# Attention scores of a field-pair tower: two quads or three in one TensorE batch

## The edit

From the second tile on, the scores come in batches of three slots (`SCORED = 3`), with a shorter one where a tile, or the cut at slot 20 of the last tile, ends; the first tile keeps two. A tile of 32 slots thus has 11 batches and not 16. A batch follows the split matmuls of the slot behind its last one, as before. `fm` keeps four buffers (`HELD = 4`). The semaphore of the scores now counts slots and not batches. Where the buffer for the next slot's direct relu comes free only in the batch behind this slot, ScalarE does that relu behind this slot's split relus.

```diff
+SCORED = 3
+HELD = 4
...
+        def score_batches():
+
+            ends = (SLOTS0,) + tuple(begin(t) for t in range(2, TILES)) + (begin(TILES - 1) + CUT, ALL)
+            first, out = 0, []
+            for end in ends:
+                n = 2 if end == SLOTS0 else SCORED
+                out += [(f, min(f + n, end)) for f in range(first, end, n)]
+                first = end
+            return out
+
+        batches = score_batches()
+        batch_behind = {end: (first, end) for first, end in batches}
+
+        def held(n):
+
+            return max(n - HELD + 1, 0)
+
+        def scored_behind(n):
+
+            return next(end for first, end in batches if n < end)
...
             def relu_x(n):
                 act.wait_ge(s_xmm, n + 1)
-                wait(act, s_scores, batches_done(n - 4))
+                wait(act, s_scores, held(n))
                 relu(n, 0, XBANKS, 0, shape(n).xb).then_inc(s_relux, 1)
...
             for n in range(ALL):
                 t, k = place(n)
+                late = n + 1 >= HELD and n + 1 < ALL and scored_behind(n + 1 - HELD) == n
                 if n + 1 < ALL:
                     high_part(n + 1)
-                    relu_x(n + 1)
+                    if not late:
+                        relu_x(n + 1)
...
                 relu_y(n)
+                if late:
+                    relu_x(n + 1)
...
-                last.then_inc(s_scores, 1)
+                    last.then_inc(s_scores, 1)
...
                 split(n)
-                if n % 2 == 0 and n > 0:
-                    score(n // 2 - 1)
-            score(ALL // 2 - 1)
+                if n in batch_behind:
+                    score(range(*batch_behind[n]))
+            score(range(*batch_behind[ALL]))
```

More of the change, by code:

```diff
@@ L126, in field_attention_tower @@
         low = sb("low", [128, 2, SPLIT_COLS], f32r)
-        fm = sb("fm", [128, 4, SLOT_COLS])
+        fm = sb("fm", [128, HELD, SLOT_COLS])
         gnn_sb = sb("gnn_sb", [128, TILES, DIM])
@@ L289, in split_pairs @@
                       ap=[[AHEAD * SLOT_COLS, 128], [sh.yb, YBANKS], [sh.pairs, sh.rows], [1, sh.yb]])
-        def batches_done(n):
-            return n // 2 + 1 if n >= 0 else 0
         block = ctx.enter_context(nc.Block())
@@ L518, in softmax_max @@
                 else:
-                    dve.wait_ge(s_scores, ALL // 2)
+                    dve.wait_ge(s_scores, ALL)
                     nc.vector.tensor_reduce(neg_max[:, :], pp[:, SCX:SCX + 2, 0:PAIRS // 2], axis=mybir.AxisListType.XY,
@@ L664, in make_diag @@
                 if q >= 2:
-                    act.wait_ge(s_scores, strip_end(q - 2))
+                    act.wait_ge(s_scores, strip_slots(q - 2)[1])
                 dst = AP(tensor=diag[q % 2], offset=32, ap=[[STRIP_COLS, 128], [32, STRIP]])
@@ L693, in relu @@
                 sh = shape(n)
-                dst = AP(tensor=fm, offset=n % 4 * SLOT_COLS + first,
-                         ap=[[4 * SLOT_COLS, 128], [width, banks], [sh.pairs, sh.rows], [1, width]])
+                dst = AP(tensor=fm, offset=n % HELD * SLOT_COLS + first,
+                         ap=[[HELD * SLOT_COLS, 128], [width, banks], [sh.pairs, sh.rows], [1, width]])
                 src = pp[:, bank:bank + banks, 0:sh.rows * width].rearrange("p c (g i) -> p c g i", g=sh.rows)
@@ L712, in scores_out @@
             def scores_out(u):
-                act.wait_ge(s_scores, (begin(u + 1) if u < TILES - 1 else begin(u) + CUT) // 2)
+                act.wait_ge(s_scores, begin(u + 1) if u < TILES - 1 else begin(u) + CUT)
                 wait(act, s_square, u)
@@ L748, in _ @@
                 for q in range(2, STRIPS):
-                    if n == 2 * strip_begin(q) + (q <= TILE // STRIP):
+                    if n == strip_slots(q)[0] // 2 * 2 + (q <= TILE // STRIP):
                         make_diag(q)
@@ L853, in split, with score @@
                 last.then_inc(s_ymm, 1)
[L855 to L862, removed]
+            def score(quads):
+                for n in quads:
+                    t, k = place(n)
+                    if t > 0 and k == 0:
+                        pe.wait_ge(s_sc_out, t)
+                    if t == TILES - 1 and k == CUT:
+                        pe.wait_ge(s_sc_out, TILES)
                     pe.wait_ge(s_diag, strip_of(n) + 1)
@@ L878, in score @@
                             for g in range(QUAD):
-                                row, at = row_of(n) + r + g, n % 4 * SLOT_COLS + (r + g) * sh.pairs + c * width
-                                rhs = AP(tensor=fm, offset=at, ap=[[4 * SLOT_COLS, 128], [1, width]])
+                                row, at = row_of(n) + r + g, n % HELD * SLOT_COLS + (r + g) * sh.pairs + c * width
+                                rhs = AP(tensor=fm, offset=at, ap=[[HELD * SLOT_COLS, 128], [1, width]])
                                 window = 32 + 32 * (row % STRIP) - row // QUAD
```

## The program it belongs to

```
inner  = x[:, row] * x[:, col]                  # 528 pairs of 33 fields, 512 samples, 128 dims
fm     = relu(einsum('bpd,ad->bpa', inner, attn_W) + attn_b)
scores = einsum('ba,bpa->bp', gnn_feature, fm)
attn   = softmax(scores, axis=1)
out    = einsum('bp,bpd->bd', attn, inner) * 100
```

## The kernel as it stood

| what | value |
|---|---|
| median of three runs | 623.09 us (621.78 to 623.13) |
| profiled execution, time | 623.02 us |
| profiled execution, span | 621.2 us |
| TensorE matmul (PE) busy | 600.6 us, 97% |
| VectorE (DVE) busy | 567.9 us, 91% |
| ScalarE (ACT) busy | 520.3 us, 84% |
| score matmuls (L882) | 2816, 129.5 us busy |
| granted TensorE clock, mean | 0.997 |

### One profiled run, no edit

One profiled execution on the slowest core, in us unless ns is written; L12 is line 12 of the kernel. 1 busy time (PEld: TensorE's weight loads), 2 busy tenths in 40 slices (PEclk: granted clock), 3 DMA queues, 4 the chain that ended last, 5 costly groups with the idle time before them and its releaser, 6 DMA issues.

```text
span 621.2 us, 12414 instructions
## 1 busy us (share of the span) xinstructions
PE 600.6 (97%) x4995; PEld 443.3 (71%) x4995; DVE 567.9 (91%) x361; ACT 520.3 (84%) x646; POOL 226.6 (36%) x143
## 2 busy tenths in 40 slices
PE   3789999999999999999999999999999999999998
PEld 2679888877776777777766777777766777765765
DVE  3599999999999999999999999999999999999943
ACT  2879999999998898888898889978898878788641
POOL 6784788847888478888000000000000000000000
PEclk9899999999999999999999999999999999999999
DMA  2113111130114423121302000010002511002200
GB/s 64 43 40 153 33 33 34 35 153 23 32 34 111 161 60 73 33 67 31 141 0 79 22 22 23 22 44 1 2 1 70 165 43 43 22 1 87 64 36 14
DMA packets 44237, 32.86 MB, mean 53 GB/s; under 512 B 22867, under 2 KB 40534, under 8 KB 43670
## 3 DMA queue, kind: packets, MB, share of 16 engines
q1 hardware_dynamic: 39382, 15.03, 9.5%
q0 software_dynamic: 4800, 17.05, 8.6%
HBM read 20.98 MB, written 11.08 MB: 52 GB/s over the span
## 4 chain that ended last, share of the span: by engine, by line
PE 70%; DVE 14%; issue 12%; ACT 2%; POOL 1%; DMA 1%; DVEq 0%; ACTq 0%
PE pp L849 30%; PE pp L834 16%; PE pp L882 14%; DVE low L476 8%; DVE prod L433 4%; PE pp L892 4%; PE pp L800 2%; PE pp L925 1%; POOL rows L382 1%; PE pp L941 1%; DVE zT L502 1%; ACT fm L697 1%; PE pp L808 1%; DVE neg_max L516 0%; ACT high L689 0%
## 5 line engine op out<-in xcount | busy, mean ns | idle before, releaser
L697 ACT ACTIVATE fm<-pp,attn_b_sb 128x512 f32<-128x512 f32 (+9 forms) x396 | 313.8, 835 | 69.5 <-PE pp L849 45.9
L433 DVE TENSOR_TENSOR prod<-emb 128x2112 f32<-128x2112 f32 (+5 forms) x140 | 302.8, 2168 | 23.0 <-ACT emb L629 9.4
L476 DVE TENSOR_TENSOR low<-prod,high 128x1536 fp32r<-128x1536 f32 (+3 forms) x132 | 220.8, 1673 | 8.7 <-ACT high L689 7.9
L398 POOL DMA_INDIRECT rows<-in_tbl_dram,ids_sb x99 | 180.8, 1826 | 51.2 <-issue 29.3
L689 ACT ACTIVATE high<-prod 128x1536 fp32r<-128x1536 f32 (+3 forms) x132 | 189.2, 1433 | 2.5 <-DVE prod L433 2.4
L849 PE MATMUL pp<-high,w_hi 128*128 128x512 f32 (+3 forms) x396 | 172.5, 436 | 0.6 <-ACT fm L697 0.6
L834 PE MATMUL pp<-prod,wT 128*128 128x288 f32 (+5 forms) x528 | 160.8, 427 | 5.8 <-DVE prod L433 4.8
L849 PE MATMUL pp<-low,w_hi 128*128 128x512 f32 (+3 forms) x396 | 151.5, 383 | 0.3 <-DVE low L476 0.3
L849 PE MATMUL pp<-high,w_lo 128*128 128x512 f32 (+3 forms) x396 | 150.8, 381 | 0.0
L882 PE MATMUL pp<-fm,diag 128*32 128x264 f32 (+4 forms) x2816 | 129.5, 329 | 1.4 <-issue 1.3
L834 PEld LDWEIGHTS pp<-prod,wT 128*128 128x128 f32 x528 | 94.0, 190 | 51.5 <-issue 25.4
(11 more groups left out here) (74 smaller groups left out, 150.6 us busy)
## 6 DMA issues: line engine op xcount, KB each, us to landing
rows_scratch<-rows POOLq DMA_DIRECT2D x4, 2048.0 KB, 7.3
yrows<-rows_scratch SPq DMA_DIRECT2D x29, 256.0 KB
rows<-in_tbl_dram,ids_sb POOLq DMA_INDIRECT x132, 3.3
square_scratch<-square SPq DMA_DIRECT2D x4, 528.0 KB, 2.7
ymat<-square_scratch SPq DMA_DIRECT2D x116, 16.0 KB
rows<-in_W_top_dram SPq DMA_DIRECT2D x1, 768.0 KB, 5.3
emb<-rows_scratch SPq DMA_DIRECT2D x1, 768.0 KB, 8.5
square_scratch<-ytmp SPq DMA_DIRECT2D x1, 512.0 KB, 3.9
```

Source lines behind the costliest of these rows:

```text
L398: pool.indirect_dma_start(out=rows[:, f, :], out_offset=None, in_=tables[f], in_offset=bass.IndirectOffsetOnAxis(ap=ids_sb[:, t, f:f + 1], ...
L433: return nc.vector.tensor_tensor(o, a, b, ALU.mult)
L476: nc.vector.tensor_tensor(low[:, s, 0:YBANKS * sh.ycols].rearrange("p (c g i) -> p c g i", c=YBANKS, g=sh.rows), split_pairs(n), high[:, s ...
L697: return nc.scalar.activation(dst, src, ACT.Relu, bias=attn_b_sb[:, 0:1])
```

## Timing with the edit

Run time stayed within half a per cent, up by 0.27%.

| | before | changed |
|---|---|---|
| median | 622.67 us (8 runs, 621.78 to 623.49) | 624.3 us (8 runs, 623.9 to 624.72) |
| ratio | | 1.0027, 95% interval 1.0016 to 1.0038 |
| profiled execution: time, span | 623.02, 621.2 us | 623.9, 622.1 us |
| TensorE busy | 600.6 us | 597.2 us |
| VectorE busy | 567.9 us | 567.9 us |

The kernel became 1.6 us slower, a small but clear loss. TensorE has 3.4 us less busy time, VectorE none.

The account below looks back on a forecast made before the run. The prediction took TensorE to set the pace, with VectorE 97% busy. Dropping 15 batches at about 0.18 us saves 2.7 us, most of it kept: 620.9 us forecast, range 616.5 to 630.

Parts of the forecast that it names:

- Two product buffers allow VectorE about that: Short slots behind a three-slot batch: two buffers let VectorE get about far enough ahead, 6.3 us of TensorE against 8.0 us.
- TensorE sets the pace: Where the change acts: TensorE busy for all 130 us of the second tile, VectorE 126.06 us, ScalarE 115.35 us.
- The 2.7 us saved on TensorE: Three tiles with 11 batches for 16 drop 15 batches at about 0.18 us each, 2.7 us in all.
- The 0.18 us for the steps into and out of a batch: Split into a batch 2.38 us instead of 2.30, direct matmuls behind it 0.86 us instead of 0.76.
- All of it in the last, where it has 7 us: Last tile: its whole share of the 2.7 us saving is kept, since VectorE has 7 us left there.
- The way to a slower kernel: ScalarE can't work ahead; TensorE waits 0.4 us in some 30 batches, 12 us less 2.7: 632 us; chance of slower 0.32.

## Review

### Why the prediction was wrong

**The main cause.** The change loses 1.6 us because TensorE and VectorE wait for each other in turns, and batches of three lengthen these waits by more than they save. Between 160 and 590 us TensorE stands idle for VectorE's products and remainders for 5.2 us, where it did for 2.2 us before, 3.0 us more; VectorE's waits for ScalarE's `high`, which hang on TensorE, grow from 1.55 to 2.20 us a tile. Most is lost where VectorE has the softmax of the tile before to do and its products come late: from slot 1 to slot 7 of the second tile TensorE takes 26.85 us instead of 25.99 us, 0.86 us more, and 0.82 us more in the third. From slot 7 to 25 the dropped batches give back only 0.57 and 0.60 us. With a third of one VectorE operation, `low`, left out of both kernels from the second tile on, TensorE's idle time for VectorE is gone, and the same change gains 2.05 us (619.8 to 617.75 us) instead of losing 1.6 us. The 3.0 us more of idle time less these 2.05 us come near the 0.9 us between the two profiled executions. So the saving on TensorE is real, and it is VectorE's load that keeps it from the end.

**"Two product buffers allow VectorE about that."** This is the step that failed: the overlap. The prediction took two product buffers to let VectorE work far enough ahead to feed two short slots behind a batch of three, so that most of the saving would be kept. They don't. In the slots without scores TensorE is done sooner than VectorE's next operands come: in slots 5 and 6 of the second tile it stood idle for 0.44 and 0.70 us, where the kernel before has one wait of 0.47 us. Then the batch of three holds the split matmuls back 0.90 us longer than one of two (2.81 against 1.91 us). ScalarE stood idle 0.74 and 0.52 us for them ahead of VectorE's first wait, and VectorE waited 0.98 us for its `high`. So the engines lost time on both sides of a batch. All three of VectorE's waits in a tile stand behind batches that are also followed by transposes of the next tile's embeddings; what share of the waits is theirs isn't shown. Moving the batches didn't help: with the second and third tile begun by a batch of two, which put a weighted-sum multiply behind four batches of each, single waits of VectorE reached 1.10 us and the kernel took 627.79 us; batches of two, moved by one slot, took 623.59 us against 623.18 us.

**"TensorE sets the pace."** Right for most of the second and third tile, but not where the change lost its time. I read it from 200 to 330 us, where TensorE was busy for 130.00 us of 130. There it holds: from slot 7 to 25 of the second tile the kernel before took 82.23 us, and as much with VectorE made lighter. But VectorE held TensorE up in the slots with the softmax: 25.99 us from slot 1 to 7, and 25.25 us with VectorE lighter. My window left out just these: TensorE's waits for VectorE's product stood at 190.94 us (0.47 us) and 334.05 us (0.37 us), ahead of the window and behind it. From slot 24 to 28 of the last tile VectorE held it up by another 1.77 us. Nor had VectorE much room inside my window: of its 3.94 us of idle time 1.55 us were waits for `high`, and 2.1 us were 21 gaps of 0.10 us between a `low` and the product that waits for it.

**The 2.7 us saved on TensorE.** Right in kind. The 0.18 us for the steps into and out of a batch held, and a batch has a fixed part of its own that I left out: three slots take 2.81 us and two 1.91 us, another 0.11 us per batch dropped. With 0.29 us, 15 batches would be 4.4 us. With VectorE lighter 2.05 us arrived: about 1.05 us in slots 7 to 25 of the second and of the third tile, nothing in slots 7 to 19 of the fourth. The Trainium skill, TensorEngine Tiling (Array Packing), section Key Properties, says that a change of tiling mode drains the engine; a price for each run of 32-column score matmuls among the 128-column ones agrees with that, but no run here separates the drain from other causes.

**"All of it in the last, where it has 7 us."** The last tile was to keep the whole saving, since VectorE idles for 7 us of the window from 480 to 600 us. Wrong, and a misread row: of these 7.0 us 5.5 us are three waits behind 588 us, at the kernel's end (1.61, 1.17 and 2.76 us), where there is no more work to put into them. VectorE's lag on the kernel before stayed at 0.80 us from the fourth tile's start to its slot 30, so nothing was gained there, and the last batch, one slot longer, cost 0.10 us.

**The way to a slower kernel.** I named TensorE waiting for ScalarE's relus, 632 us. The loss came by other waits, TensorE's for VectorE and VectorE's for `high`, and was far smaller. The relu put behind the split ones, which looked like the weak point, is what makes batches of three bearable: with it put back ahead of them the kernel took 634.66 us.

### What to carry to other kernels

When two engines are both nearly full and tied by two-deep buffers, taking work off one of them can gain nothing; lighten the other one first, as a test, and see whether the saving appears. Compare the kernel with its lightened twin stretch by stretch: where the time stays, the other engine sets the pace; where it falls, the lightened one does. A window that leaves out the slots with special work can show one engine full and hide that another holds it up just outside. Fewer and longer batches save their fixed price but lengthen the gap that the other engines have to bridge: compare that gap with what the buffers hold before counting the saving.

### What the runs showed of the hardware

A run of 32-column score matmuls between 128-column ones had a price of about 0.3 us beside its matmuls in the second tile (0.29 us from single steps, 0.35 us from six slots of the lightened kernels), of which only 0.18 us lies in the visible steps into and out of it. That is more than I had read from the kernel before. It doesn't hold everywhere: in the fourth tile, with the other work of the slots placed otherwise, two batches fewer saved nothing (54.69 against 54.58 us from slot 7 to 19 of the lightened kernels).
